# Graph attention on one core: scores with the keys on the rows, exponential straight from PSUM

### Which function is being tuned?

```python
# x: (16, 512, 256) float32, adj: (512, 512) of 0 and 1 (about 1.6% ones), 8 heads of 32
h = maximum(layernorm(x), 0)                       # no scale or shift, eps 1e-5
q, k, v = h @ Wq + bq, h @ Wk + bk, h @ Wv + bv    # each split into 8 heads
scores = einsum('bqhd,bkhd->bhqk', q, k) / sqrt(32) + (1 - adj) * -1e9
out = einsum('bhqk,bkhd->bqhd', softmax(scores), v)
return x + out @ Wo + bo
```

### Which lines change?

The probabilities are now made with the keys on the rows, so that they need no turn. A row's maximum (over keys, for each query) is found beforehand from a separate narrow score product of the high parts of q and k alone (32 contracted rows, one row group for each of the four heads, "quad"), which VectorE masks and reduces five slots ahead. The maxima are split into high and low parts, turned by TensorE, copied to SBUF and put by DMA into eight further rows of the stack (the fourth product, low by low, is left out). For each unit TensorE first writes the mask into PSUM by a product with a scaled identity, and adds scores minus maxima to it; ScalarE takes the exponential straight from PSUM. The sums over the keys come from GpSimd (three additions of 128x512 for each head) and a product with ones; VectorE takes the reciprocal of 512 columns from PSUM. The output product uses plain float32 in place of three products of split parts, the value bias is folded into the output bias, the normalization moves from GpSimd to VectorE, the taking of v from VectorE to ScalarE, and the jobs share one PSUM bank. A batch has eight slots of four units.

```diff
+    MROW = 3 * HD
+    KROWS = MROW + 2 * G
+    SLOTS = 2 * TT
+    MAX_AHEAD = 5
+    PV_BEHIND = 2
+    JOBS = ("q0", "k0", "o0", "o1", "q1", "k1", "v0", "v1")
-        ps_scores = [bank(f"ps_scores{i}") for i in range(SB)]
-        ps_turn = [bank(f"ps_turn{i}") for i in range(TB)]
+        ps_max = [bank(f"ps_max{j}") for j in range(G)]
+        ps_prob = [bank(f"ps_prob{i}") for i in range(2)]
         ps_attn = bank("ps_attn")
-        ps_job = [bank(f"ps_job{i}") for i in range(2)]
+        ps_job = bank("ps_job")
 @block.gpsimd
+            def add(n, k, j):
+                ...
+                pool.tensor_tensor(sums[g][:, j, :], first, probsT[k][:, j, :], ALU.add).then_inc(added, 1)
 @block.tensor
-            def turn(b, u):
-                ...
-                for k in range(TT):
-                    block_k = slice(k * P, (k + 1) * P)
-                    mm = pe.transpose(ps_turn[(b * UNITS + u) % TB][:, block_k], probs[:, u % SR, block_k],
-                                      ident[:, :])
+            def quad(s):
+                n, t = divmod(s + MAX_AHEAD, TT)
+                ...
+                wait(pe, max_taken, (n * TT + t) * G)
+                ...
+                for j in range(G):
+                    rows = slice(j * HD, (j + 1) * HD)
+                    mm = pe.matmul(ps_max[j][:, :], part_hi[f"q{g}"][rows, t * P:(t + 1) * P],
+                                   part_hi[f"k{g}"][rows, :], start=True, stop=True)
+                mm.then_inc(max_done, 1)
+            def attend(s):
+                n, k = divmod(s - PV_BEHIND, TT)
+                ...
+                if k == TT - 1:
+                    wait(pe, added, adds(n, TT - 1, G - 1))
+                    guest(s, 0)
+                    for j in range(G):
+                        mm = pe.matmul(ps_max[0][j * HD:(j + 1) * HD, :], ones[:, :], sums[g][:, j, :],
+                                       start=True, stop=True)
+                    mm.then_inc(sums_done, 1)
+            def unit(s, j):
+                ...
+                wait(pe, probs_ready, q - 1)
+                ...
+                pe.matmul(dst[:, :], mask_diag[:, :], maskT[:, k, :], start=True, stop=False)
+                pe.matmul(dst[:, :], stacks[g][:KROWS, 1, j, k * P:(k + 1) * P], stacks[g][:KROWS, 0, j, :],
+                          start=False, stop=True).then_inc(scores_done, 1)
+            def job(s, part):
+                ...
+                if part == 0:
+                    before, its = job_before(s)
+                    if before:
+                        wait(pe, job_taken[before], its + 1)
+                ...
+                    mm = pe.matmul(ps_job[:, t * D:(t + 1) * D], attnT[b % 2][g][:, rows], w_raw["o"][:, g, :],
+                                   start=(g == 0), stop=(g == DT - 1))
+            for s in range(FIRST_SLOT, LAST_SLOT):
+                quad(s)
+                attend(s)
+                unit(s, 0)
+                turn_maxima(s)
+                turn_h(s)
+                job(s, 0)
+                unit(s, 1)
+                job(s, 1)
+                unit(s, 2)
+                job(s, 2)
+                unit(s, 3)
+                job(s, 3)
 @block.vector
-                dve.tensor_tensor_reduce(scores[:, u % SR, :], ps_scores[(b * UNITS + u) % SB][:, :],
-                                         mask[:, u % TT, :], 1.0, 3e38, ALU.add, ALU.min,
-                                         neg_max[:, u:u + 1]).then_inc(masked_ready, 1)
+            def maximum(s, j):
+                ...
+                dve.tensor_tensor_reduce(masked_out[j % 2][:, :], ps_max[j][:, :], mask[:, t, :], 1.0, -3e38, ALU.add, ALU.max,
+                                         row_max[n % DT][:, t, j:j + 1]).then_inc(max_taken, 1)
+            def invert(s):
+                ...
+                wait(dve, sums_done, n + 1)
+                dve.reciprocal(inv_sum[:, :], ps_max[0][:, :]).then_inc(inv_ready, 1)
+            for s in range(FIRST_SLOT, LAST_SLOT):
+                maximum(s, 0)
+                maximum(s, 1)
+                ...
+                low_part(s)
+                take_out(s)
+                maximum(s, 2)
+                invert(s)
+                maximum(s, 3)
+                normalize(s)
+                low_h(s)
+                split_maxima(s)
+                layer_norm(s)
 @block.scalar
+            def exponential(s, j):
+                ...
+                wait(act, scores_done, q + 1)
+                if j == 0:
+                    wait(act, attn_done, (n - 1) * TT + k + 1)
+                if n > 0:
+                    wait(act, added, adds(n - 1, max(k, 1), j))
+                act.activation(probsT[k][:, j, :], ps_prob[q % 2][:, :], ACT.Exp).then_inc(probs_ready, 1)
```

More of the change, by code:

```diff
@@ L50, in gnn_attention @@
     G = P // HD
-    UNITS = HEADS * TT
-    GU = G * TT
+    GROUPS = DT * B
     SCALE = 1.0 / math.sqrt(HD)
-    LAG = 3
-    SB = 2
-    TB = 3
-    STEPS = 6
[L58 to L83, removed]
+    MROW = 3 * HD
+    KROWS = MROW + 2 * G
+    assert N == 512 and D == 256 and G == 4 and TT == 4 and DT == 2
+    SLOTS = 2 * TT
+    MAX_AHEAD = 5
+    PV_BEHIND = 2
+    FIRST_SLOT = -10
+    LAST_SLOT = SLOTS * (B + 1) + 4
+    JOBS = ("q0", "k0", "o0", "o1", "q1", "k1", "v0", "v1")
+    JOB_OF = {"q": 1, "k": 1, "o": -1, "v": 1}
+    WARM_UP = 40
+    STEPS = 6
     x_tiles = x.rearrange("b (t p) d -> b p t d", p=P)
@@ L124, in gnn_attention @@
         v_sb = [sb(f"v_sb{i}", [P, TT, D]) for i in range(2)]
[L126 to L136, removed]
+        masked_out = [sb(f"masked_out{i}", [P, N]) for i in range(2)]
+        row_max = [sb(f"row_max{g}", [P, TT, G]) for g in range(DT)]
+        max_cols = [sb(f"max_cols{g}", [P, TT, P // (2 * TT), 2]) for g in range(DT)]
+        max_rows = [sb(f"max_rows{g}", [P, P]) for g in range(DT)]
+        probsT = [sb(f"probsT{k}", [P, G, N]) for k in range(TT)]
+        sums = [sb(f"sums{g}", [P, G, N]) for g in range(DT)]
+        inv_sum = sb("inv_sum", [P, N])
+        attnT = [[sb(f"attnT{i}{g}", [P, N]) for g in range(DT)] for i in range(2)]
         y = sb("y", [P, TT, D])
@@ L200, in has, with has_group, job_at, job_before @@
             return 0 <= b < B
[L202 to L210, removed]
+        def has_group(n):
+            return 0 <= n < GROUPS
+        def job_at(s):
+            if s < FIRST_SLOT:
+                return None, 0
+            b, f = divmod(s, SLOTS)
+            j = JOBS[f]
+            b += JOB_OF[j[0]]
+            return (j, b) if has(b) else (None, 0)
+        def job_before(s):
+            for at in range(s - 1, FIRST_SLOT - 1, -1):
+                j, b = job_at(at)
+                if j:
+                    return j, b
+            return None, 0
+        def adds(n, k, j):
+            return (n * (TT - 1) + k - 1) * G + j + 1
         block = ctx.enter_context(nc.Block())
@@ new lines, in _ @@
+            pool.wait_ge(ident_ready, 1)
+            pool.affine_select(out=ident[:, :], in_=ident[:, :], compare_op=ALU.not_equal, fill=1.0,
+                               base=0, pattern=[[-1, P]], channel_multiplier=1).then_inc(ident_ready, 1)
+            pool.memset(minus_half[:, :], -0.5).then_inc(consts_ready, 1)
+            pool.wait_ge(consts_ready, 1)
+            inverse_deviation(0)
+            pool.memset(ones[:, :], 1.0).then_inc(consts_ready, 1)
+            for g in range(DT):
+                pool.memset(max_cols[g][:, :, :, :], 0.0).then_inc(consts_ready, 1)
@@ new lines, in _ @@
+            pool.memset(pick[:, :, :], 0.0).then_inc(pick_ready, 1)
+            for i in range(2):
+                pool.wait_ge(pick_ready, i + 1)
+                pool.affine_select(out=pick[:, :, :], in_=pick[:, :, :], compare_op=ALU.not_equal, fill=-1.0,
+                                   base=-i, pattern=[[-2, G], [0, N]], channel_multiplier=1).then_inc(pick_ready, 1)
+            pool.wait_ge(loaded["bv"], 16)
+            pool.tensor_copy(bv_wide[:, :, :],
+                             b_col["v"][:, :].unsqueeze(2).to_broadcast([P, DT, P])).then_inc(bv_wide_ready, 1)
@@ L309, in residual @@
+            def add(n, k, j):
+                g = n % DT
+                wait(pool, probs_ready, (n * TT + k) * G + j + 1)
+                if k == 1:
+                    wait(pool, sums_done, n - 1)
+                    first = probsT[0][:, j, :]
+                else:
+                    wait(pool, added, adds(n, k - 1, j))
+                    first = sums[g][:, j, :]
+                pool.tensor_tensor(sums[g][:, j, :], first, probsT[k][:, j, :], ALU.add).then_inc(added, 1)
             def residual(b):
@@ L326, in _ @@
-            inverse_deviation(0)
-            for b in range(-1, B + 1):
-                if has(b - 1):
-                    residual(b - 1)
-                    widen(b - 1, 1)
-                    if has(b):
-                        split_attention(pool, b - 1, 0)
```

(118 more changed lines are left out.)

536 lines of the change are left out of this document (260 added, 276 removed).

### Where does the old version spend its time?

One profiled execution on the slowest core, in us unless ns is written; L12 is line 12 of the kernel. 1 busy time (PEld: TensorE's weight loads), 2 busy tenths in 40 slices (PEclk: granted clock), 3 DMA queues, 4 the chain that ended last, 5 costly groups with the idle time before them and its releaser, 6 DMA issues.

```text
span 738.8 us, 16541 instructions
## 1 busy us (share of the span) xinstructions
PE 718.5 (97%) x5028; PEld 527.4 (71%) x5028; DVE 630.8 (85%) x1597; ACT 616.0 (83%) x1461; POOL 220.7 (30%) x271
## 2 busy tenths in 40 slices
PE   6889999999999999999999999999999999999997
PEld 5666777786677777677777677777677777677764
DVE  4798888898988888988898988888988888888874
ACT  2698888898888888888899888889888888888873
POOL 1305214152421615224151421515233161520211
PEclk8999999999999999999999999999999999999999
DMA  6555555453665545565454555545465453545601
GB/s 185 138 141 127 140 146 146 112 136 100 163 143 135 128 108 138 123 169 146 100 141 99 150 143 143 130 101 143 116 172 143 115 138 96 142 114 144 143 30 58
DMA packets 69142, 95.73 MB, mean 130 GB/s; under 512 B 9920, under 2 KB 35776, under 8 KB 69056
## 3 DMA queue, kind: packets, MB, share of 16 engines
q1 hardware_dynamic: 69056, 94.67, 51.3%
HBM read 19.14 MB, written 8.39 MB: 37 GB/s over the span
## 4 chain that ended last, share of the span: by engine, by line
PE 92%; ACT 2%; DVE 2%; issue 2%; DMA 1%; SPq 0%; ACTq 0%; DVEq 0%
PE ps_turn L366 28%; PE ps_job L391 24%; PE ps_scores L355 19%; PE ps_attn L382 17%; PE ps_job L425 2%; PE ps_job L405 2%; DMA mask<-in_adj_dram 1%; ACT probs L636 1%; DVE scores L473 1%; ACT probsT L645 0%; ACT parts L656 0%; DVE probsT L483 0%; DVE hT_lo L498 0%; PE ps_job L439 0%; SPq L217 0%
## 5 line engine op out<-in xcount | busy, mean ns | idle before, releaser
L636 ACT ACTIVATE probs<-scores,neg_max 128x512 f32<-128x512 f32 x512 | 369.5, 722 | 93.2 <-DVE neg_max L473 82.8
L473 DVE CUSTOM_DVE_ANT_0 scores<-ps_scores,mask 128x512 f32<-128x512 f32 x512 | 349.8, 684 | 69.3 <-PE ps_scores L355 60.0
L366 PE MATMUL ps_turn<-ident,probs 128*128 128x128 f32 x2048 | 306.6, 272 | 1.4 <-ACT probsT L645 1.4
L366 PEld LDWEIGHTS ps_turn<-ident,probs 128*128 128x128 f32 x2048 | 253.5, 140 | 47.2 <-ACT probs L636 2.7
L355 PE MATMUL ps_scores<-stacks 128*128 128x512 f32 x512 | 227.6, 445 | 2.9 <-DVE neg_max L473 2.6
L355 PEld LDWEIGHTS ps_scores<-stacks 128*128 128x128 f32 x512 | 96.2, 188 | 114.7 <-DVE neg_max L473 95.0
L645 ACT ACTIVATE probsT<-ps_turn 128x512 f32<-128x512 f32 x304 | 176.1, 579 | 0.3 <-PE ps_turn L366 0.3
L483 DVE COPY probsT<-ps_turn 128x512 f32<-128x512 f32 x208 | 142.6, 686 | 0.4 <-PE ps_turn L366 0.4
L382 PE MATMUL ps_attn<-probsT,v_sb 128*32 128x512 f32 x1024 | 136.0, 604 | 1.1 <-DVE probsT L483 1.1
L322 POOL COPY inv_wide<-row_inv 128x512 f32<-128x512 f32 x32 | 19.7, 616 | 257.8 <-DVE row_inv L515 257.8
L636 ACT ACTIVATION_READ_ACCUMULATOR probs<-scores,neg_max 128x1 f32 x512 | 96.2, 188 | 0.0
(11 more groups left out here) (68 smaller groups left out, 812.1 us busy)
## 6 DMA issues: line engine op xcount, KB each, us to landing
stacks<-parts SPq DMA_DIRECT2D x512, 128.0 KB, 2.5
y<-in_x_dram SPq DMA_DIRECT2D x16, 512.0 KB, 3.9
out_dram<-y SPq DMA_DIRECT2D x32, 256.0 KB, 2.9
x_in<-in_x_dram SPq DMA_DIRECT2D x15, 512.0 KB, 4.0
mask<-in_adj_dram SPq DMA_DIRECT2D x1, 1024.0 KB, 8.4
x_in<-in_x_dram SPq DMA_DIRECT2D x4, 128.0 KB, 2.4
wk_raw<-in_L_gnn_Wk_dram SPq DMA_DIRECT2D x1, 256.0 KB, 3.6
wq_raw<-in_L_gnn_Wq_dram SPq DMA_DIRECT2D x1, 256.0 KB, 3.8
```

Of the source, the lines that this page charges most:

```text
L366: mm = pe.transpose(ps_turn[(b * UNITS + u) % TB][:, block_k], probs[:, u % SR, block_k], ident[:, :])
L473: dve.tensor_tensor_reduce(scores[:, u % SR, :], ps_scores[(b * UNITS + u) % SB][:, :], mask[:, u % TT, :], 1.0, 3e38, ALU.add, ALU.min, n ...
L636: act.activation(probs[:, u % SR, :], scores[:, u % SR, :], ACT.Exp, bias=neg_max[:, u:u + 1], scale=-1.0, accum_out=row_sum[:, u:u + 1]). ...
```

### What were the times without the change?

| | before |
|---|---|
| median time of 3 runs | 740.68 us |
| span of the profiled execution (its own time on the chip) | 738.8 us |
| TensorE matmul busy | 718.5 us (97%) |
| VectorE busy | 630.8 us (85%) |
| ScalarE busy | 616.0 us (83%) |
| GpSimd busy | 220.7 us (30%) |
| mean granted TensorE clock | 0.995 |
| starts of the first and the last of the 32 reciprocals (line 515) | 56.5 and 726.1 us |

### What happened to the run time?

New time over old: 1.152, so slower.

The kernel after took 852.62 us (median of 4 runs, 849.99 to 855.16) against 740.89 us before: a ratio of 1.152, 95% interval 1.148 to 1.156. The change made it slower by 112 us, and the time lies 4.6 us above the range that was given.

What follows compares the result with a forecast made beforehand. The prediction took VectorE and the quad's wait behind the reciprocal to bound batches: 46.4 to 49 us each, over 16 batches with 40 to 45 us for filling and draining, 782 to 829 us. It predicted 802 us, range 735 to 848.

Steps and rivals of the forecast that it cites:

- reciprocal of 512 columns: On VectorE, widened from 16 columns: 3.1 to 4.4 us each, twice a batch, 6.2 to 8.8 us.
- filling and draining: Time outside the 16 batches, at the kernel's start and end: 40 to 45 us.
- the next quad: TensorE's next narrow products wait for VectorE's last maximum, which stands behind the reciprocal; no separate size given.
- the forecast batch: One of 16 batches after the change, two slots with a reciprocal and six others: 46.4 to 49 us.
- the single job bank: The forecast noted that there is now one job bank, beside the quad's wait; no separate size given.
- TensorE's own work falls to about 40 us: TensorE's work per batch, from about 43.2 us, with the turns' 12.9 us removed and new products added.
- mask products, quads and column sums: New TensorE work per batch: 32 mask products 7.4 us, eight quads about 2 us, two column sums about 1 us each.
- VectorE then sets the end, with 42 to 45 us busy: VectorE bounds each batch with maxima, wide reciprocals and remaining passes: 42 to 45 us busy.
- The 32 maxima: VectorE's masked maxima per batch, at 0.684 + 0.083 us each: 24.5 us.
- the two slots with a reciprocal: Slots of a batch where the quad's maximum stands behind the reciprocal: 7.6 to 8.9 us.
- the other six: Slots of a batch without a reciprocal: 5.2 us.
- The forecast's rival, 720 us: Reciprocal about 0.7 us, VectorE slack, 5.3 us slots, 42.4 us batches: 720 us; faster by over 0.5% given 0.24.

### Why was the prediction wrong?

The main cause of the slowdown: the work that the change put on TensorE is as much as the turns that it took away, and TensorE no longer runs without waits. In a whole batch TensorE was busy 44.0 of 44.0 us before and 44.15 of 49.1 us after. Sixteen batches at 5.1 us more are 81 us; filling and draining, 36.9 us before and 67.0 us after by runs with half the batches, add 30 us. The two make up the measured 112 us. Of the 5 us without work in a batch, 2.5 us are two waits behind the reciprocal and 1.6 us waits for the single PSUM bank of the jobs.

**The direction was right, and so was the reciprocal.** The forecast put the reciprocal of 512 columns at 3.1 to 4.4 us, worked out from the 243 ns of one of 16 columns; it took 3.35 us. The mechanism holds too: the next quad (the four narrow products for the maxima) waits for a maximum that stands behind the reciprocal, 1.25 us twice a batch. With a copy in the reciprocal's place the kernel took 806.5 us and the batch fell from 49.1 to 46.4 us.

**The step that failed is filling and draining, taken as 40 to 45 us.** That is near the size of the kernel before (36.9 us), and nothing of the change was added to it. The measured 67 us put the time outside the range, since the forecast batch of 46.4 to 49 us held but for 0.1 us, at its upper end. Against the middle of the forecast about half of the miss is the fixed part (25 us) and half the batch (22 us). The first mask product came at 58.1 us, while the kernel before began its scores at 26.6 us. The runs name five parts of this fill, which do not add up, since they overlap: the chain of maxima before the first unit (11.3 us earlier without maxima), the single job bank (from there another 10.5 us earlier with a second one), the jobs that stand before the first unit by the fixed order (without maxima and with one bank, 8.0 us earlier with two of them moved), the clock at 0.55 to 0.84 while TensorE waits there (4.2 us earlier with a few idle transposes), and GpSimd's set-up beside VectorE's first normalization (3.0 us earlier when it waits). At the end, eight additions of GpSimd, the sums, the reciprocal and the output product stand in a row: 23 us after the last mask product, against 16 us after the last score product before.

**"TensorE's own work falls to about 40 us" was wrong.** It is 44.15 us. The terms named in the forecast (43.2 less 12.9 for the turns, and 7.4, 2 and 2 for mask products, quads and column sums) give 41.7 us and not 40. The 43.2 us were low, since the distance from the first to the last reciprocal holds the short last half batch; from reciprocal to reciprocal of the same group it is 44.1 us. A quad takes 0.44 us to the next instruction, not 0.25, so eight take 3.5 us. A mask product's scores follow after 0.23 us only behind another plain product, after 0.34 us behind an attention or column-sum product and after 0.42 us behind a float32 output product, so that 32 take 9.3 us, not 7.4. The turns were taken off at the right size, but the new products were priced at their best spacing.

**"VectorE then sets the end, with 42 to 45 us busy" was wrong.** It was busy 38.7 us. The 32 maxima were priced at 0.684 + 0.083 us, 24.5 us a batch, but the accumulator's read overlaps the next pass and they start 0.62 us apart: 20 us. VectorE sets the end only in the two slots with a reciprocal, 7.2 us each where 7.6 to 8.9 were forecast; the other six are TensorE's and average 5.8 us, where 5.2 were forecast. The two errors cancelled in part: that 49.1 us came out at the upper end of the forecast batch is in part luck.

**The single job bank was named, but priced neither in the slots nor in the fill.** Without the row maxima a bank is free; a second job bank then took the batch from 44.4 to 40.9 us, the first mask product from 46.8 to 36.3 us and the time from 760.9 to 709.3 us, below both kernels. In the changed kernel itself TensorE's waits for the one bank are 1.6 us in the batch shown and 4.2 us in the fill; a second bank was not tried there, since all eight are in use.

**The forecast's rival, 720 us, did not come about:** it needed a reciprocal of 512 columns at about 0.7 us and slots of 5.3 us. A copy at 0.68 us in the reciprocal's place still left 806.5 us, with slots of 5.8 us on average.

### What carries over to other kernels?

When work is taken off the engine that bounds a kernel, list what replaces it there line by line, at the distance between starts behind the instruction that will really stand before it. Price filling and draining from the new order of the work (what stands before the first unit, and what is left after the last), never from the old kernel. An engine with idle time has no room for a long block if others wait on its short instructions: the 3.35 us reciprocal on VectorE (73% busy) and the 3.7 us block on ScalarE (45% busy) both show it. When buffers are cut from two to one, price the wait in the fill too, where no other work covers it.

### What did the runs show of the hardware?

- Less work on TensorE gave no time back: without the mask products TensorE waited 2.20 us at a reciprocal, the granted clock was 0.50 in the stretch behind that wait, and the time went from 852.6 to 859.0 us.
- VectorE's normalization of 128x256 took 6.45 us for four beside GpSimd and 1.38 us without it; in the batches, with GpSimd adding, one took up to 1.37 us, and without the additions none took over 0.42 us.
- VectorE's reciprocal took 243 ns for 16 columns and 3352 ns for 512, about 6.3 ns a column; a masked maximum of 512 columns took 682 ns.
- Logarithm and exponential loaded a table each time they took turns: 64 loads of 1.28 us in one run.
- The chain of waits gave GpSimd's additions 21% of the span; without them the kernel was 14 us shorter, of 853 us.
